# The arrival of sequence 0: root on ScalarE, inverse and bias on VectorE, one column a step

**Profiler page.** The page is one execution under the profiler, slowest core; times in us unless marked ns, Lnnn a source line. Parts: engine busy times, 40 slices in busy tenths (PEclk is TensorE's granted clock), DMA queues, the critical chain, the costliest instruction groups (busy, mean ns, idle before and its releaser), DMA issues.

```text
span 654.7 us, 10448 instructions; the slowest of 8 cores (650.9 to 654.7 us)
## 1 busy us (share of the span) xinstructions
PE 636.5 (97%) x3191; PEld 306.0 (47%) x3252; DVE 339.5 (52%) x687; ACT 361.2 (55%) x516; POOL 189.0 (29%) x170
## 2 busy tenths in 40 slices
PE   5898999999999999999999999999999999999998
PEld 5554544444444444444454544444444444444443
DVE  4887363846955693666556446262270343227031
ACT  4897746770884378067603443677078437806750
POOL 1068974002502130231018665100510250033011
PEclk8999999999999999999999999999999999999999
DMA  7959999044761773296267000000420150033002
GB/s 232 318 82 127 186 225 156 3 129 145 212 212 76 183 227 106 87 225 201 81 189 184 2 1 1 1 2 0 161 98 0 38 192 30 0 129 130 1 16 115
DMA packets 42166, 73.62 MB, mean 112 GB/s; under 512 B 19584, under 2 KB 24704, under 8 KB 42112
## 3 DMA queue, kind: packets, MB, share of 16 engines
q1 hardware_dynamic: 29280, 47.22, 25.0%
q0 software_dynamic: 12688, 25.69, 16.6%
q10 hardware_dynamic: 144, 0.03, 0.0%
HBM read 61.40 MB, written 16.78 MB: 119 GB/s over the span
## 4 chain that ended last, share of the span: by engine, by line
PE 91%; DVE 5%; issue 2%; DMA 1%; DVEq 0%; SPq 0%
PE s L447 17%; PE s L393 17%; PE q L401 17%; PE s L433 17%; PE s L364 14%; PE s L440 4%; PE s L376 4%; DVE bnout L520 1%; DVE bnout L521 1%; DMA stage<-x 1%; DVE a L535 1%; PE tb L385 1%; DVE pT L601 0%; DVE mv L522 0%; PE q L337 0%
## 5 line engine op out<-in xcount | busy, mean ns | idle before, releaser
L943 ACT ACTIVATE hb<-s,fb1c 128x512 bf16<-128x512 f32 x256 | 172.2, 689 | 99.1 <-PE s L393 98.8
L393 PE MATMUL s<-pT,v1sb 128*128 128x512 bf16 x501 | 146.5, 379 | 0.6
L401 PE MATMUL q<-hb,u2sb 128*128 128x512 bf16 x501 | 146.3, 379 | 0.6
L364 PE MATMUL s<-xT 128*128 128x512 bf16 (+3 forms) x626 | 120.4, 349 | 4.3 <-DVE hb L601 2.2
L447 PE MATMUL s<-w2sb,cf 128*128 128x512 bf16 x502 | 116.3, 379 | 0.5
L433 PE MATMUL s<-w2sb,xT 128*128 128x512 bf16 x500 | 116.1, 379 | 0.6
L1040 POOL TENSOR_TENSOR stage<-stage,b2b 128x1024 f32<-128x1024 f32 x32 | 75.9, 2375 | 109.2 <-DMA stage<-x 86.8
L1049 POOL DMA_DIRECT2D out<-stage x31 | 18.9, 609 | 294.2 <-DVE stage L675 294.2
L364 PEld LDWEIGHTS s<-xT 128*128 128x128 bf16 x640 | 60.2, 99 | 60.7 <-issue 4.5
L675 DVE TENSOR_TENSOR stage<-s,stage 128x512 f32<-128x512 f32 x64 | 41.6, 686 | 88.7 <-PE s L447 85.5
L974 POOL TENSOR_TENSOR cf<-cf,scaled 128x512 f32<-128x512 f32 (+2 forms) x72 | 78.0, 1102 | 28.8 <-ACT scaled L837 27.9
(11 more groups left out here) (77 smaller groups left out, 473.8 us busy)
## 6 DMA issues: line engine op xcount, KB each, us to landing
stage<-x SPq DMA_DIRECT2D x80, 512.0 KB, 5.0
out<-stage POOLq DMA_DIRECT2D x31, 512.0 KB, 3.4
w2sb<-W POOLq DMA_DIRECT2D x8, 512.0 KB, 23.9
v1sb<-V POOLq DMA_DIRECT2D x4, 512.0 KB, 7.0
u2sb<-U POOLq DMA_DIRECT2D x4, 512.0 KB, 11.5
b2b<-b SPq DMA_DIRECT2D x1, 512.0 KB, 13.1
u1sb<-U POOLq DMA_DIRECT2D x1, 512.0 KB, 6.4
v2sb<-V POOLq DMA_DIRECT2D x1, 512.0 KB, 27.4
```

The source lines that it names most:

```text
L364: ins = e.matmul(sbank[bank][:, 0:w], own[:, dc * 512 + s_ * 128:dc * 512 + (s_ + 1) * 128], other[:, dc * 512:dc * 512 + w], start=(dc == ...
L393: ins = e.matmul(sbank[bank][:, :], v1sb[:, rc * 4096 + fc * 128:rc * 4096 + (fc + 1) * 128], pT[t][:, rc * 512:(rc + 1) * 512], start=(rc ...
L401: ins = e.matmul(qbank[rc][:, :], u2sb[:, fc * 256 + rc * 128:fc * 256 + (rc + 1) * 128], hbf[fc % 4][:, :], start=(fc == 0), stop=(fc == 31))
L943: e.activation(out=hbf[fc % 4][:, :], in_=sbank[bank][:, :], func=AFT.Gelu_apprx_tanh, bias=fb1c[:, fc:fc + 1]).then_inc(s_free[bank], 1)
```

**Old kernel.**

| What | Before |
|---|---|
| median of 3 runs, us | 657.6 |
| profiled execution: its time, us | 656.19 |
| profiled execution: span of the slowest core, us | 654.7 |
| PE busy over the span, us | 636.5 (97%) |
| DVE busy, us | 339.5 (52%) |
| ACT busy, us | 361.2 (55%) |
| 12 to 18 us: PE busy, us; granted clock | 3.27 of 6; 0.50 |
| 22 to 40 us: PE, DVE, ACT busy, us | 16.87, 16.11, 16.59 of 18 |
| 52 to 60 us: PE busy, us | 6.77 of 8 |
| 60 to 100 us: PE, DVE, ACT busy, us | 39.79, 21.46, 23.78 of 40 |

**Reference program.**

```python
xn = (x - mean(x)) / sqrt(var(x) + 1e-5)              # per token, over D = 1024
r = rsqrt(max(sum(xn * xn), 1e-12))
sim = (xn * r) @ (xn * r).T                           # per sequence
counter = softplus(sum(relu(sim), axis=-1) @ W1 + b1)
H = gelu(xn @ U1 @ V1 + fb1)
out = x + concat([xn, counter]) @ W2 + H @ U2 @ V2 + b2
```

**Modification.** ScalarE takes sqrt(var + eps) straight from the aggregated statistics; VectorE takes its reciprocal and the bias -mean/std, and leaves out the sum, the reciprocal of the variance and the sign change it made before. ScalarE's bias activation goes, and so do VectorE's two normalises (tiles 1 and 3), which ScalarE now does. All of it goes by single columns, where tiles 12 to 15 went in pairs. The statistics of a tile are two halves and an aggregation that the order places apart. The factor r is built from VectorE's inverse, with two multiplications by a column. The orders on VectorE, ScalarE and GpSimd are new.

```diff
-SCALES = tuple((i, i + 1) for i in range(12)) + ((12, 14), (14, 16))
-BY_VECTOR = (1, 3)
...
-        def scale_square(n):
-            j0, j1 = SCALES[n]
-            mean, var = moments(0, j0, j1)
-            e.wait_ge(bn_done[0], j1)
-            shifted = after(e.tensor_scalar(out=columns(a2, j0, j1, 0), in0=var, scalar1=1e-5, scalar2=None,
-                                            op0=ADD))
-            if j0 not in BY_VECTOR:
-                e.tensor_scalar(out=y2[:, j0:j1], in0=mean, scalar1=-1.0, scalar2=None, op0=MUL)
-            e.wait_ge(v_col, shifted)
-            e.reciprocal(columns(i2, j0, j1, 0), columns(a2, j0, j1, 0)).then_inc(inv_square, 1)
-
-        def normalise_first(i):
-            n = next(n for n, (_, j1) in enumerate(SCALES) if i < j1)
-            e.wait_ge(inv_done, n + 1)
-            if i >= 2:
-                xntok_read(e, 0, i - 2)
-            dst = xntok[i % 2][:, :]
+        def half_stats(i, h):
+            if h == 0:
+                e.wait_ge(x_full[i % 12], 16 * (i // 12 + 1))
+            o = bnout[:, 12 * (i % 4):12 * (i % 4) + 12]
+            last_half[i] = after(e.bn_stats(o[:, 6 * h:6 * h + 6], slots[i % 12][:, 512 * h:512 * h + 512]))
+
+        def whole_stats(i):
+            e.wait_ge(v_col, last_half[i])
+            e.bn_aggr(mv[0][:, 2 * i:2 * i + 2], bnout[:, 12 * (i % 4):12 * (i % 4) + 12]).then_inc(bn_done[0], 1)
+
+        def inverse(i):
+            e.wait_ge(std_done, i + 1)
+            e.reciprocal(nr[0][:, i:i + 1], i2[:, i:i + 1]).then_inc(inv_done, 1)
+
+        def shift(i):
             mean, _ = moments(0, i, i + 1)
-            e.tensor_scalar(out=dst, in0=slots[i % 12], scalar1=mean, scalar2=nr[0][:, i:i + 1],
-                            op0=SUB, op1=MUL).then_inc(xn_vector, 1)
+            e.wait_ge(inv_done, i + 1)
+            e.tensor_scalar(out=biasn[0][:, i:i + 1], in0=mean, scalar1=nr[0][:, i:i + 1], scalar2=-1.0,
+                            op0=MUL, op1=MUL).then_inc(stat_done[0], 1)
+            r_part(i)
+
+        def r_part(i):
+            _, var = moments(0, i, i + 1)
+            e.tensor_scalar(out=a2[:, 16 + i:17 + i], in0=var, scalar1=VAR_MIN, scalar2=nr[0][:, i:i + 1],
+                            op0=MAX, op1=MUL).then_inc(part_done, 1)
 
         def r_squared(m):
             j0, j1 = FACTORS[m]
-            _, var = moments(0, j0, j1)
-            e.wait_ge(inv_square, next(n for n, (_, k) in enumerate(SCALES) if k == j1) + 1)
-            settle(e.scalar_tensor_tensor(out=columns(a2, j0, j1, 1), in0=var, scalar=VAR_MIN,
-                                          in1=columns(i2, j0, j1, 0), op0=MAX, op1=MUL))
-            e.reciprocal(columns(i2, j0, j1, 1), columns(a2, j0, j1, 1)).then_inc(r_square, 1)
+            e.wait_ge(part_done, j1)
+            for j in range(j0, j1):
+                ins = e.tensor_scalar(out=y2[:, 16 + j:17 + j], in0=a2[:, 16 + j:17 + j],
+                                      scalar1=nr[0][:, j:j + 1], scalar2=None, op0=MUL)
+            settle(ins)
+            e.reciprocal(columns(i2, j0, j1, 1), columns(y2, j0, j1, 1)).then_inc(r_square, 1)
...
-                tile_stats(0)
-                scale_square(0)
-                tile_stats(1)
-                scale_square(1)
-                tile_stats(2)
-                scale_square(2)
-                normalise_first(1)
-                tile_stats(3)
-                scale_square(3)
+                half_stats(0, 0)
+                half_stats(0, 1)
+                whole_stats(0)
+                half_stats(1, 0)
+                half_stats(1, 1)
+                inverse(0)
+                whole_stats(1)
+                shift(0)
+                half_stats(2, 0)
+                inverse(1)
+                shift(1)
+                half_stats(2, 1)
+                whole_stats(2)
+                half_stats(3, 0)
+                half_stats(3, 1)
+                inverse(2)
+                whole_stats(3)
+                shift(2)
+                half_stats(4, 0)
+                half_stats(4, 1)
+                inverse(3)
+                shift(3)
+                whole_stats(4)
+                half_stats(5, 0)
+                half_stats(5, 1)
                 r_squared(0)
-                normalise_first(3)
-                tile_stats(4)
-                scale_square(4)
-                tile_stats(5)
-                scale_square(5)
+                whole_stats(5)
+                inverse(4)
+                half_stats(6, 0)
+                shift(4)
+                half_stats(6, 1)
+                inverse(5)
+                whole_stats(6)
+                shift(5)
+                half_stats(7, 0)
+                half_stats(7, 1)
+                inverse(6)
+                shift(6)
+                sim_row(0, 0)
+                whole_stats(7)
+                half_stats(8, 0)
                 r_squared(1)
-                tile_stats(6)
-                scale_square(6)
-                sim_row(0, 0)
                 sim_row(0, 1)
+                half_stats(8, 1)
+                inverse(7)
+                whole_stats(8)
                 sim_row(0, 2)
-                tile_stats(7)
-                scale_square(7)
+                half_stats(9, 0)
+                inverse(8)
                 sim_row(0, 3)
-                tile_stats(8)
-                scale_square(8)
+                half_stats(9, 1)
+                shift(7)
                 sim_row(0, 4)
+                whole_stats(9)
+                shift(8)
                 r_squared(2)
+                half_stats(10, 0)
+                inverse(9)
+                half_stats(10, 1)
+                whole_stats(10)
+                shift(9)
+                half_stats(11, 0)
+                half_stats(11, 1)
                 sim_row(0, 5)
-                tile_stats(9)
-                scale_square(9)
+                whole_stats(11)
+                half_stats(12, 0)
+                sim_row(0, 6)
+                inverse(10)
+                half_stats(12, 1)
+                inverse(11)
+                whole_stats(12)
+                shift(10)
+                half_stats(13, 0)
+                shift(11)
                 r_squared(3)
-                tile_stats(10)
-                scale_square(10)
-                sim_row(0, 6)
-                tile_stats(11)
-                scale_square(11)
+                half_stats(13, 1)
+                whole_stats(13)
+                r_squared(4)
+                inverse(12)
                 sim_row(0, 7)
-                tile_stats(12)
-                r_squared(4)
+                half_stats(14, 0)
+                inverse(13)
+                half_stats(14, 1)
+                shift(12)
                 sim_row(0, 8)
-                tile_stats(13)
-                scale_square(12)
-                tile_stats(14)
+                whole_stats(14)
+                half_stats(15, 0)
+                half_stats(15, 1)
                 sim_row(0, 9)
-                tile_stats(15)
-                scale_square(13)
+                inverse(14)
+                whole_stats(15)
+                inverse(15)
+                shift(13)
+                shift(14)
+                shift(15)
                 r_squared(5)
...
-        def inv_root(n):
-            j0, j1 = SCALES[n]
-            e.wait_ge(inv_square, n + 1)
-            e.activation(out=nr[0][:, j0:j1], in_=i2[:, j0:j1], func=AFT.Sqrt).then_inc(inv_done, 1)
-
-        def bias(n):
-            j0, j1 = SCALES[n]
-            e.wait_ge(inv_done, n + 1)
-            for i in range(j0, j1):
-                ins = e.activation(out=biasn[0][:, i:i + 1], in_=y2[:, i:i + 1], func=AFT.Copy,
-                                   scale=nr[0][:, i:i + 1])
-            ins.then_inc(stat_done[0], 1)
+        def deviation(i):
+            e.wait_ge(bn_done[0], i + 1)
+            e.activation(out=i2[:, i:i + 1], in_=mv[0][:, 2 * i + 1:2 * i + 2], func=AFT.Sqrt,
+                         bias=epsc[:, :]).then_inc(std_done, 1)
...
-            n = next(n for n, (_, j1) in enumerate(SCALES) if i < j1)
-            if i == SCALES[n][0]:
-                bias(n)
-            e.wait_ge(stat_done[0], scales_before(i) + 1)
+            e.wait_ge(stat_done[0], i + 1)
             if i >= 2:
...
-        inv_root(0)
+        deviation(0)
+        deviation(1)
         normalise(0)
-        inv_root(1)
+        normalise(1)
+        deviation(2)
         transposed(0, 0)
-        inv_root(2)
+        transposed(0, 1)
+        deviation(3)
         normalise(2)
-        transposed(0, 1)
-        inv_root(3)
+        normalise(3)
+        deviation(4)
         transposed(0, 2)
+        r_root(0)
         transposed(0, 3)
-        r_root(0)
-        inv_root(4)
+        deviation(5)
         normalise(4)
+        deviation(6)
         r_copy(0, 0)
-        inv_root(5)
-        r_root(1)
         normalise(5)
         transposed(0, 4)
-        inv_root(6)
+        r_root(1)
+        deviation(7)
```

(73 more changed lines are left out.)

**Effect.** New time over old: 0.9976, so close to no change.

The changed kernel takes 656.22 us (median of 21 runs, 654.55 to 657.18) against 657.69 us (21 runs, 655.39 to 659.12) before: 1.5 us less by the medians. The ratio is 0.9976, 95% interval 0.9968 to 0.9984, which is 0.24% or 1.6 us. The traced execution of after took 656.94 us with a span of 655.4 us, that of before 656.19 us and 654.7 us: the two traces stand the other way round than the medians. So stages are compared over all eight cores and over two traces of before, and not on the two slowest cores.

What follows compares the result with a forecast made beforehand. TensorE, nearly always busy from the first similarity rows on, was taken to bound the kernel. 657.6 - 1.0 (ahead of row 4) - 0.3 (behind it) = 656.3 us, range 653.6 to 659.8.

Steps and rivals of the forecast that it cites:

- What bounds the stretch: From the first similarity rows on: TensorE is nearly always busy, so only its gaps (waits of 2.75 and 2.19 us) can return.
- ScalarE gains 3.0 us: On ScalarE: 14 bias activations of 0.39 us removed, two normalises of 1.24 us added, a net gain of about 3.0 us.
- The first tile gets worse, to about 11.6 us: At the start: ScalarE takes tile 1's root before normalising tile 0, which starts at about 11.6 us, not 9.90.
- Row 4 starts 1.0 us earlier: Ahead of similarity row 4: it starts near 24.9 us, not 25.91, gaining 1.0 us of TensorE's time.
- The walk: Up to row 4: new orders with measured durations put tile 2's transposes about 1 us later, tile 4's about 0.5 us earlier.
- The middle gains 0.3 us: Behind row 4: of TensorE's 2.19 us wait, laid to VectorE's stretched small operations, 0.3 us gained on average.
- The way to a slower end: Low clock past 20 us costs 1.5 us, three more stretched operations 2.5 us: 661.5 us; slower by over 0.5%: chance 0.13.

Runs made afterwards that it cites:

- TENSOR_SCALAR 128x2, added: The changed kernel with one- and two-column TENSOR_SCALARs added on VectorE, results unread, in two runs at different places: 655.08 and 655.79 us.
- second trace of before: The kernel before, run once more unaltered for another trace and the spans of every core: 657.82 us, ratio 1.001.

**Why the prediction was right in its sum and wrong in its two main steps.**

The forecast was 656.3 us and 656.22 us was measured, but that is luck: two errors of about 2 us each offset each other. The main cause of the measured outcome is one that it put at 0.3 us. In the kernel before, a VectorE operation on two columns (TENSOR_SCALAR, 128x2) took 2.53 to 4.13 us while GpSimd was adding, and 0.17 us where GpSimd was idle. VectorE freed the PSUM banks late, and TensorE waited 2.04 to 2.19 us on every core. The changed kernel has no TENSOR_SCALAR on two columns there, and those on one column are not held. With single columns alone in the kernel before, the wait was gone on all cores and the kernel took 653.93 us, ratio 0.9948. The rest of the change gave back 1.8 us of those 3.4 (0.9976 against 0.9948), by a later start and a new short wait.

- **What bounds the stretch.** Said: TensorE, nearly always busy from the first similarity rows on, so only its gaps can be won. Right: with the wait gone it is busy for 12.00 of 12 us from 40 to 52 us and 8.00 of 8 from 52 to 60 on the slowest core.
- **ScalarE gains 3.0 us.** Wrong. Its busy time is 361.2 us in both traces. 14 bias activations of 0.29 us went and two normalises of 1.24 us came, as forecast, but the roots cost more: 16 of 0.29 us, with eps as a bias, and not 14 of 0.20. That is 4.1 - 2.5 - 1.8, about nothing. VectorE gains 4.9 us (339.5 to 334.6), about 3.3 of them the held operations (0.91 + 2.74 less what they take alone, 0.16 and 0.17) and 1.6 the two normalises.
- **The first tile gets worse, to about 11.6 us.** Right in kind: on the slowest core its normalise starts at 11.09 us, and the first transposes start at 11.4 to 12.0 us on the mean of the cores (three traces), against 10.2 before. That the root of tile 1, put ahead of it, delays it is read from ScalarE's order and was not taken out in a run.
- **Row 4 starts 1.0 us earlier.** This step failed, in sign: it starts about 1.2 us later on the mean of the cores (25.91 against 24.72 us, three traces of each order). The walk went by durations measured in the kernel before, where TensorE's clock was nearly back at full speed from 18 us on. In the changed kernel the first transposes come later and leave TensorE idle longer, and on the slowest core the granted clock was 0.50 (1.2 GHz) up to 22 us, where before it was 0.94 from 18 us on; over all cores it was 0.56 to 0.70 there, against 0.93 to 0.99. Transposes took 1.01 us and not 0.61, row 1 took 1.92 us and not 1.04; the copies behind them came late on ScalarE, and with them the next normalise. With 40 more idle matmuls in the warm-up and 16 ahead of tile 2's transposes the clock was 1.00 there, row 4 started at 24.07 us and the kernel took 653.55 us. The low clock thus costs the start about 2 us (1.8 against the mean of the three traces, 2.2 against the one of after), which is the whole loss: at full clock the new orders reach row 4 earlier than the kernel before does (24.07, one trace, against 24.72 us). With VectorE normalising tiles 1 and 3 again, row 4 stayed at 26.37 us: those moved normalises are not the reason.
- **The middle gains 0.3 us.** This term failed in size: from row 4 to the projection the cores need 61.1 us after, and 62.8 us (eleven of the sixteen cores traced) or 64.4 us (five) before. On those five the granted clock fell behind the wait (to 0.56 to 0.59 for some 4 us, on the one read closely), which took another 1.6 to 1.7 us. 0.5 to 0.7 us come back as a new wait of TensorE for a tile that ScalarE normalises late, at about 67 us. The forecast took any small operation beside GpSimd to be at risk, expected twice as many of them, and gave no working for its 0.3 us. The trace of before already had the difference, 2.74 us for a TENSOR_SCALAR on 128x2 and 0.15 us on 128x1, and the forecast did not part them by width.
- **The way to a slower end.** It named the clock staying low past 20 us at 1.5 us, and that came, at about 2 us. Its second half, three more stretched operations, did not: none was. Its terms add up to 661.6 us and not 661.5, and they lie above the upper end of the stated range, 659.8 us.

The two parts give +1.2 - 2.2 = -1.0 us on the mean core. The spans of all timed executions agree: 653.8 us on the mean core over 43 executions of before, 652.7 us over 21 of after, 1.1 us less. On the slowest core it is 655.9 against 654.6 us, 1.3 us less. Over the 43 executions of before, the 122 cores with a mean clock of 0.997 spanned 652.3 us and the 130 cores at 0.992 or lower 655.2 us, and in 36 of the 43 the slowest core is one of the latter: so the slowest core is mostly one whose clock fell. How much of the last 0.3 us comes from that is open.

**What to carry to other kernels.**

Sort small operations of VectorE by kind and width before costing them: beside a busy GpSimd, a TENSOR_SCALAR on one column cost 0.13 to 0.22 us here, and one on two columns could cost an add of GpSimd or several. When an order is walked, take TensorE's durations at the clock that its idle time will leave it, and look at what delays its first work: here first transposes that came 1.5 us later brought a low clock that cost about 2 us. A forecast that hits the time says nothing of its steps; here one run of a single part (653.93 us) showed the change's best piece and that the rest of it costs 1.8 us (0.9976 against 0.9948).

**What the runs showed of the hardware.**

A TENSOR_SCALAR on 128x2, both operands in SBUF, that starts while GpSimd adds is held until an add ends; the same on 128x1 is not (1.03 and 0.135 us, one behind the other). VectorE's timeline of the kernel before, slowest core:

```profile
50.67 0.17 DVE L540 RECIPROCAL i<-a 128x2 f32<-128x2 f32 x1
...
55.61 0.17 DVE L535 TENSOR_SCALAR a<-mv 128x2 f32<-128x2 f32 x1
```

and GpSimd's there:

```profile
49.25 2.24 POOL L974 TENSOR_TENSOR cf<-cf,scaled 128x512 f32<-128x512 f32 x2
...
52.87 2.49 POOL L974 TENSOR_TENSOR cf<-cf,scaled 128x512 f32<-128x512 f32 x2 [0.86 <-ACT scaled L837]
57.02 0.19 POOL L959 CAST rs<-nr 128x4 bf16<-128x4 f32 x1 [1.66 <-ACT nr L809]
```

The same instruction takes 2.74 us at 47.83 us, beside the adds, and 0.17 us at 55.61 us, where GpSimd is idle. The RECIPROCAL on two columns starts inside an add and takes 0.17 us. Over all cores of all eight traces, up to 95 us (in brackets how often):

| Operation | Started while GpSimd adds, us | GpSimd idle, us |
|---|---|---|
| TENSOR_SCALAR 128x2 of the kernel before, output `a` | 2.53 to 2.96 (14); while it hands out descriptors 4.13 (2) | 0.17 (16) |
| TENSOR_SCALAR 128x2, added | 0.37 to 1.03 (24) | none |
| TENSOR_SCALAR 128x1, any | 0.13 to 0.22 (443) | 0.14 to 0.22 |
| SCALAR_TENSOR_TENSOR 128x2 and 128x4 | 0.50 to 2.12 (27) | 0.13 to 0.17 (117) |
| RECIPROCAL 128x2 | 0.17 (48) | 0.17 |

No run took GpSimd's adds away; that they hold the operation is read from this table and from the ends: each of the 67 operations on two or four columns that took over 0.3 us ends 0.02 to 0.05 us behind an add. One case is not in the table: the TENSOR_SCALAR on two columns behind the held one (its output is `y`) starts as the hold ends, where one add gives way to the next, and takes 0.15 to 0.16 us on all 16 cores.

A SCALAR_TENSOR_TENSOR with two SBUF inputs is held too (2.10 us for 128x4, its end at 54.18 us, GpSimd's adds ending at 54.15); one that started 0.03 us ahead of GpSimd's adds (43.05 and 43.08 us) took 0.14 us. The Trainium skill, page "SBUF — State Buffer", section "Who interferes with whom", says that VectorE in a two-port mode, or with two SBUF inputs against a GpSimd operation that reads SBUF, shares a pair of ports with GpSimd, and that whoever comes first keeps it for its whole instruction. The traces agree with it on operations with two SBUF inputs: they are held beside GpSimd's adds (0.50 to 2.12 us) and not otherwise (0.13 to 0.17 us). The Trainium skill, page "VectorE: DVE Perf Modes", section "Mode 2×_2P — use both read ports for one tensor", says of TENSOR_SCALAR that this mode splits the outermost dimension that is longer than one in two halves, one for each port. A single column has no such dimension, and it was never held (0.13 to 0.22 us). That the mode is why two columns are held is an inference: no run set the mode apart from the width.

What was not expected, and what keeping the ports for one instruction does not account for: the hold can outlast the add that began it. VectorE's timeline of the second trace of before, core 3:

```profile
47.63 2.95 DVE L535 TENSOR_SCALAR a<-mv 128x2 f32<-128x2 f32 x1
```

and GpSimd's:

```profile
46.77 1.96 POOL L974 TENSOR_TENSOR cf<-cf,scaled 128x512 f32<-128x512 f32 x2
48.66 0.57 POOL L981 DMA_DIRECT2D v1sb<-V  x1
49.25 2.25 POOL L974 TENSOR_TENSOR cf<-cf,scaled 128x512 f32<-128x512 f32 x2
```

The operation starts inside one pair of adds, lets their end at 48.73 us and the descriptors up to 49.23 us pass, and ends at 50.58 us, where the first add of the next pair is done (49.25 + 1.28). Kept for one instruction, the ports would have come free at 48.05 us (46.77 + 1.28). On cores 0 and 2 it started while GpSimd handed out descriptors and took 4.13 us. Why it gets no turn in between, no run here tells.
